# Two feed-forward layers on one core: where the projections stand in TensorE's order, and in which banks

## The edit

On TensorE `attn_out` is called two batches ahead, as the last call of a batch, and no longer after the first hidden pair of the batch before; `centred` and `variance` come one place earlier among the hidden pairs; the down projection is made in two parts, tiles 0 and 1 before `spread_rstd` and tile 2 after it. The output projection has bank 0 of pA and the down projection bank 1, in all batches, and the waits follow. On VectorE `add_attn` comes at the head of a batch, `plus_epsilon` after the second product, and `h_norm` before the addition of the down projection; two scans of the recurrence and the quantisation of tokens come after that addition. On ScalarE the centred copies come before the second GELU.

```diff
--- before.py
+++ after.py
@@ -683,12 +683,12 @@
                     c = l * BATCH + b
                     if 1 <= b <= BATCH:
                         gelu(c - 1, 0)
+                    if 1 <= b < BATCH:
+                        centred_copies(b)
                     if l == 1 and 3 <= b:
                         second_part(b - 3)
                     if 1 <= b <= BATCH:
                         gelu(c - 1, 1)
-                    if 1 <= b < BATCH:
-                        centred_copies(b)
                     if c == 0:
                         input_factors()
                     if l == 1 and 3 <= b:
@@ -959,7 +959,7 @@
                     c = l * BATCH + b
                     dve.wait_ge(s("y_ps"), c + 1)
                     for p, v in halves:
-                        dve.tensor_tensor(xs[p, b, v], pA[p, c % 2, :], xs[p, b, v], ALU.add).then_inc(s("attn_added"), 1)
+                        dve.tensor_tensor(xs[p, b, v], pA[p, 0, :], xs[p, b, v], ALU.add).then_inc(s("attn_added"), 1)
 
                 def plus_epsilon(b):
 
@@ -1077,6 +1077,8 @@
                 for b in range(BATCH + 1):
 
                     c = l * BATCH + b
+                    if 2 <= b < BATCH:
+                        add_attn(b)
                     if 1 <= b <= BATCH:
                         hidden_product(c - 1, 0)
                     if c == 1:
@@ -1087,10 +1089,10 @@
                         statistics(b - 2)
                     if l == 1 and 3 <= b:
                         quant_b("tokens", b - 3)
-                    if 2 <= b < BATCH:
-                        add_attn(b)
                     if 1 <= b <= BATCH:
                         hidden_product(c - 1, 1)
+                    if 1 <= b < BATCH:
+                        plus_epsilon(b)
                     if c == 1:
                         recurrence(1)
                     if l == 1 and 3 <= b:
@@ -1099,27 +1101,25 @@
                         normalised(b - 2)
                     if 1 <= b <= BATCH:
                         hidden_product(c - 1, 2)
-                    if c == 1:
-                        recurrence(2)
-                        recurrence(3)
-                    if 1 <= b < BATCH:
-                        plus_epsilon(b)
-                    if l == 1 and 2 <= b < BATCH + 2:
-                        a = b - 2
-                        if a >= 2:
-                            dve.wait_ge(s("xqT_ps"), a - 1)
-                        quant_a("tokens", a, xn2[:, 4 * a:4 * a + 4, :].rearrange("p t d -> p (t d)"))
-                    if 1 <= b <= BATCH:
-                        dve.wait_ge(s("z_ps"), c)
-                        for p, v in halves:
-                            dve.scalar_tensor_tensor(xs[p, b - 1, v], pA[p, (c - 1) % 2, :], b2_sb[p, l:l + 1],
-                                                     xs[p, b - 1, v], ALU.add, ALU.add).then_inc(s("ffn_added"), 1)
                     if b < BATCH:
                         dve.wait_ge(s("rb_ps"), c + 1)
                         dve.wait_ge(s("cen_copied"), c + 1)
                         if c >= 2:
                             dve.wait_ge(s("a_ps"), 3 * (c - 1))
                         dve.tensor_tensor(h_norm[:, c % 2, :], pB[:, 1, :], d_cen[:, c % 2, :], ALU.mult).then_inc(s("h_done"), 1)
+                    if 1 <= b <= BATCH:
+                        dve.wait_ge(s("z_ps"), c)
+                        for p, v in halves:
+                            dve.scalar_tensor_tensor(xs[p, b - 1, v], pA[p, 1, :], b2_sb[p, l:l + 1],
+                                                     xs[p, b - 1, v], ALU.add, ALU.add).then_inc(s("ffn_added"), 1)
+                    if c == 1:
+                        recurrence(2)
+                        recurrence(3)
+                    if l == 1 and 2 <= b < BATCH + 2:
+                        a = b - 2
+                        if a >= 2:
+                            dve.wait_ge(s("xqT_ps"), a - 1)
+                        quant_a("tokens", a, xn2[:, 4 * a:4 * a + 4, :].rearrange("p t d -> p (t d)"))
                     if c == 0:
                         scaled_inputs()
                     if l == 1 and 1 <= b <= BATCH:
@@ -1338,10 +1338,10 @@
                     pe.wait_ge(s("oT_copied"), l * NT + (b + 1) * TPB)
                     if b == 0:
                         pe.wait_ge(s("raw_done"), (l + 1) * NT)
-                    if b >= 2:
-                        pe.wait_ge(s("ffn_added"), 2 * (c - 1))
+                    if c >= 1:
+                        pe.wait_ge(s("attn_added"), 2 * c)
                     for k in range(4):
-                        mm = pe.matmul(pA[:, c % 2, :], wow[l][:, k, :], o_all[:, k, b * SEQ:(b + 1) * SEQ],
+                        mm = pe.matmul(pA[:, 0, :], wow[l][:, k, :], o_all[:, k, b * SEQ:(b + 1) * SEQ],
                                        start=(k == 0), stop=(k == 3))
                     mm.then_inc(s("y_ps"), 1)
 
@@ -1396,12 +1396,16 @@
                     pe.matmul(pE[0:m, bank, :], w1g[l][:, o:o + m], h_norm[:, c % 2, :],
                               start=True, stop=True).then_inc(s("a_ps"), 1)
 
-                def ffn_out(b):
+                def ffn_out(b, parts):
                     c = l * BATCH + b
-                    for j, (o, m) in enumerate(HID_TILES):
+                    if 0 in parts and c >= 1:
+                        pe.wait_ge(s("ffn_added"), 2 * c)
+                    for j in parts:
+                        m = HID_TILES[j][1]
                         pe.wait_ge(s("hid_done"), 3 * c + j + 1)
-                        mm = pe.matmul(pA[:, c % 2, :], w2w[l][0:m, j, :], hid[0:m, j, :], start=(j == 0), stop=(j == 2))
-                    mm.then_inc(s("z_ps"), 1)
+                        mm = pe.matmul(pA[:, 1, :], w2w[l][0:m, j, :], hid[0:m, j, :], start=(j == 0), stop=(j == 2))
+                    if 2 in parts:
+                        mm.then_inc(s("z_ps"), 1)
 
                 def hidden_bias():
 
@@ -1543,36 +1547,33 @@
 
                 spread_rstd(0)
                 for b in range(BATCH):
-                    first, more = b < BATCH, b + 1 < BATCH
-
-                    second = l == 1 and 1 <= b <= BATCH
-                    if first:
-                        hidden(b, 0)
+                    more = b + 1 < BATCH
+
+                    second = l == 1 and 1 <= b
+                    hidden(b, 0)
                     if second:
                         summed_tokens(b - 1)
-                    if more and b >= 1:
-                        attn_out(b + 1)
-                    if first:
-                        hidden(b, 1)
                     if more:
                         centred(b + 1)
+                    hidden(b, 1)
                     if l == 1 and b >= 2:
                         quantised_tokens(b - 2)
-                    if first:
-                        hidden(b, 2)
                     if more:
                         variance(b + 1)
+                    hidden(b, 2)
                     if second:
                         normalised_tokens(b - 1)
-                    if first:
-                        ffn_out(b)
+                    ffn_out(b, (0, 1))
                     if second:
                         projection(b - 1, 0)
                     if more:
                         spread_rstd(b + 1)
+                    ffn_out(b, (2,))
                     if second:
                         values(b - 1)
                         projection(b - 1, 1)
+                    if b + 2 < BATCH:
+                        attn_out(b + 2)
```

## The program it belongs to

```python
def _layer(x, wqkv, qs, ksc, wo, lg, lb, w1, b1, w2, b2):
    ...
    o = local_attention(q, k, v)
    o = o.transpose(0, 2, 1, 3).reshape(b, n, INNER)
    x = x + o @ wo                                   # output projection
    h = shift_token(x)
    mu = h.mean(-1, keepdims=True)
    var = h.var(-1, keepdims=True)
    h = (h - mu) / jnp.sqrt(var + 1e-05) * lg + lb
    h = h @ w1 + b1                                  # hidden
    a, g = jnp.split(h, 2, axis=-1)
    h = a * jax.nn.gelu(g, approximate=False)
    x = x + h @ w2 + b2                              # down projection
    return x
```

## The kernel as it stood

| what | before |
|---|---|
| median of 3 runs | 679.93 us (677.32 to 680.01) |
| the profiled execution's own time | 682.46 us |
| its span | 680.6 us |
| mean granted TensorE clock | 0.955 |
| busy: TensorE, VectorE, ScalarE, GpSimd | 592.5, 538.2, 413.8, 386.2 us |
| layer 0: first hidden product of batches 0, 1, 2, 3 starts at | 174.83, 189.48, 206.73, 222.32 us |
| layer 1: the same | 388.18, 403.28, 420.69, 443.04 us |
| layer 1's successor: first score product (L1588) | 459.03 us |

### Its profile

One profiled execution on the slowest core, in us unless ns is written; L12 is line 12 of the kernel. 1 busy time (PEld: TensorE's weight loads), 2 busy tenths in 40 slices (PEclk: granted clock), 3 DMA queues, 4 the chain that ended last, 5 costly groups with the idle time before them and its releaser, 6 DMA issues. The chain is left out here.

```text
span 680.6 us, 13933 instructions
## 1 busy us (share of the span) xinstructions
PE 592.5 (87%) x5417; PEld 343.0 (50%) x5417; DVE 538.2 (79%) x836; ACT 413.8 (61%) x709; POOL 386.2 (57%) x326
## 2 busy tenths in 40 slices
PE   3899999988898878999988899886988999999985
PEld 1366666665444435666656545433533555545432
DVE  6899999995665589999997257888779998976722
ACT  3589899886411348899996313243335666656762
POOL 5889999960130197999993222440116777653331
PEclk9899999999789979999999899898895999999999
DMA  5400000000000000000000000142230000000010
GB/s 175 130 15 1 2 1 2 1 2 1 14 33 1 0 0 1 2 2 2 1 2 2 0 1 0 47 121 56 56 95 2 1 3 3 4 1 3 2 50 16
DMA packets 17053, 14.62 MB, mean 21 GB/s; under 512 B 6066, under 2 KB 15068, under 8 KB 16988
## 3 DMA queue, kind: packets, MB, share of 16 engines
q1 hardware_dynamic: 16988, 13.73, 7.0%
HBM read 6.19 MB, written 1.05 MB: 11 GB/s over the span
## 5 line engine op out<-in xcount | busy, mean ns | idle before, releaser
L403 POOL TENSOR_TENSOR arena<-arena 128x512 f32<-128x512 f32 x64 | 110.8, 1752 | 32.3 <-issue 21.2
L414 POOL TENSOR_TENSOR rn<-ss,mhalf 128x16 f32<-128x16 f32 x32 | 102.2, 3195 | 2.7
L752 ACT ACTIVATE arena<-pB 128x512 f32<-128x512 f32 x156 | 75.8, 528 | 28.5 <-PE pB L1622 26.6
L485 POOL TENSOR_SCALAR_AFFINE_SELECT arena<-arena 128x256 f32<-128x256 f32 (+1 forms) x96 | 49.2, 537 | 75.1 <-ACT arena L752 62.8
L427 POOL TENSOR_TENSOR rst<-var,mhalf 128x4 f32<-128x4 f32 x8 | 9.0, 1123 | 95.7 <-DVE var L970 95.7
L1194 DVE TENSOR_REDUCE nm<-pA 128x2 f32<-128x1024 f32 (+1 forms) x64 | 50.6, 810 | 7.8 <-PE pA L1595 4.8
L1642 PE MATMUL pE<-arena 128*9 128x256 f32 (+2 forms) x640 | 49.2, 385 | 3.6 <-DVE xs L1218 3.0
L591 ACT ACTIVATE arena<-pC,b1e_sb 128x512 f32<-128x512 f32 (+1 forms) x24 | 16.4, 683 | 57.8 <-PE pC L1392 57.8
L1463 PE MATMUL pB<-identf,arena 128*128 128x128 f32 x256 | 34.7, 279 | 18.5 <-DVE arena L1007 18.5
L1463 PEld LDWEIGHTS pB<-identf,arena 128*128 128x128 f32 x256 | 27.8, 141 | 43.6 <-DVE arena L1007 42.1
L1622 PE MATMUL pB<-arena 64*128 64x512 bf16 (+2 forms) x220 | 44.6, 325 | 4.6 <-ACT arena L752 4.0
(11 more groups left out here) (233 smaller groups left out, 1503.5 us busy)
## 6 DMA issues: line engine op xcount, KB each, us to landing
arena<-arena SPq DMA_DIRECT2D x48, 128.0 KB, 2.5
arena<-wqkv SPq DMA_DIRECT2D x2, 768.0 KB, 4.4
x_tok<-x SPq DMA_DIRECT2D x4, 256.0 KB, 5.7
out<-lru_out SPq DMA_DIRECT2D x4, 256.0 KB, 2.4
arena<-w SPq DMA_DIRECT2D x2, 341.0 KB
rope_sb<-rope SPq DMA_DIRECT2D x1, 512.0 KB, 6.2
arena<-wo SPq DMA_DIRECT2D x2, 256.0 KB
arena<-w SPq DMA_DIRECT2D x4, 64.0 KB
```

The source lines that it names most:

```text
L403: pool.tensor_tensor(ropeA[:, v].rearrange("p (h d) -> p h d", h=HEADS), raw[:, g % 2, v].rearrange("p (h d) -> p h d", h=HEADS), table[:, ...
L414: pool.tensor_tensor(rn[:, g % 2, :], ss[:, g % 2, :], mhalf[:, :], ALU.pow).then_inc(s("rn_done"), 1)
L485: pool.affine_select(v, v, [[0, v.shape[1]], [1, P]], ALU.is_ge, zero, base=0, channel_multiplier=-1).then_inc(s("e_masked"), 1)
L752: act.activation(slot[:, a, lo:hi], pB[:, a, 0:hi - lo], ACT.Exp).then_inc(s("e_done"), 1)
```

## On the chip

Run time went up by 1.6%.

The changed kernel took 690.88 us as the median of 4 runs (689.75 to 693.02), the kernel before 679.97 us beside it: a ratio of 1.0156 with an interval of 1.0128 to 1.0184. It is 1.6% slower, and 17.4 us above the forecast. The page of after, its parts 1 and 2: span, busy time, and the granted clock in 40 slices.

A forecast was written before the change was run, and what follows sets the result against it. The prediction took TensorE's order to set the pace in both feed-forward stages. From 679.9 us it took 2.3 for layer 0 and 4.1 for layer 1, giving 673.5 us, range 668.5 to 677.5.

The forecast's parts named there:

- Batch 3 stays. The later stage starts earlier by the same amount.: Layer 1's last batch keeps its time; the stage after the feed-forward starts earlier by the 4.1 us saved in layer 1.
- 17 was forecast: Batch 2 of layer 1: from 22.3 us to 17, the memset collision gone and 3.6 us of projection moved out.
- idle for about 5 us behind the weights' quantisation: Layer 0: VectorE quantises weights until 194.34 before adding the projection; centring waits for that, TensorE idle about 5 us.
- layer 0 was to save 2.3 us: Layer 0 in all: 2.3 us saved, batch 2's centring product starting hardly earlier and the later ones gaining.
- its rival: Additions and early epsilon wait cost each batch 1 us, the weights' quantisation wait lowers TensorE's clock: 684 us; slower 0.07.
- 2.1 us a batch: Middle batches of layer 0: both TensorE waits, 0.61 and 1.46 us, go away.
- 0.61 us at the centring product: Layer 0: TensorE waits 0.61 us because the output projection's sum is made only while the next hidden tile runs.
- 1.46 at the next batch's first hidden product: Layer 0: TensorE waits 1.46 us, since VectorE drains the down projection before multiplying by the spread deviations.
- Batch 0 was to end 1.2 us later: Layer 1: batch 0 to 1 saves about 2.2 us, 3.6 us of projection done ahead; batch 1's first hidden product 1.2 later.
- nearly full: Batch 1 of layer 1 was called nearly full; no separate saving was given for it.
- The memset no longer meets the scalar operation: Layer 1, batch 2: memset overlaps VectorE's 2.97 us scalar operation, TensorE waits 2.71 us; projection ends earlier, so collision should go.
- Layer 1 was to save 4.1 us: Layer 1 in all: batch 2 from 22.3 us to 17, less 1.2 before it, 4.1 us saved.

## Looking back

### Why the prediction was wrong

The forecast was 673.5 us, and the changed kernel took 690.88, against 679.97 before.

- **The main cause.** The change moved the quantisation of a batch's tokens on VectorE from behind the third hidden product to behind the addition of the down projection. In the old place it filled time in which VectorE waited for TensorE (in batch 2 VectorE is idle 3.10 us in the changed kernel, and 0.59 with the block in its old place); in the new one its 2.95 us stand ahead of the sum of the batch, on which TensorE waits (3.39 and 3.33 us). With this block alone put back, the changed kernel took 681.64 us, 9.2 us less and within 0.3% of the kernel before timed beside it (680.6); with this block alone moved in the kernel before, that one took 684.71 us against 680.6. That is 9.2 of the 17.4 us by which the forecast missed.
- **The step that failed: "Batch 3 stays. The later stage starts earlier by the same amount."** Batch 3 of layer 1 went from 15.99 to 19.84 us, and what follows the feed-forward from 221.57 to 225.17. The forecast followed TensorE's order and did not price the block that the same diff moved on VectorE. Behind batch 1 the output projection of batch 3 runs on TensorE and covers the block, so that TensorE does not wait for the sum; behind batches 2 and 3 there is no such projection left, since there is no batch 4 or 5. The same block also took 2.2 us of batch 2: 19.20 us, and 17.00 with it put back, where 17 was forecast.
- **Layer 0: right in the wait, wrong in the sum.** The forecast had TensorE idle for about 5 us behind the weights' quantisation, and 5.28 were measured; yet layer 0 was to save 2.3 us and lost 0.9. The 2.3 us came without a sum and did not set that wait against what the layer had to give: all of TensorE's idle time in layer 0 was 4.5 us before (0.79, 0.78, 1.46 and 1.46) and is 5.5 after (5.28 and 0.23). The wait also has a price behind it. TensorE's granted clock was 0.51 in the 5.0 us after it, the level of 1.2 GHz, and three pairs of products began 1.87, 1.70 and 1.47 us apart and not about 0.9, some 2.4 us. The Trainium skill says in "TensorE: Matmul & The Clock Gate", section "What's actually happening", that the throttled state is the default and that activity releases it; the trace agrees, with 1.00 ahead of the wait and 0.51 behind it. The prediction had named the lower clock only in its rival. But the trace of before has such a stretch too, at 0.52 from 189.48 to 193.00 us, some 1.7 us, and the changed kernel has none at that place; TensorE is busy 52.7 us in layer 0 before and 52.6 after. So between these two traces it is the idle time that makes the loss. In the trace of the kernel before with its tokens' block moved, whose layer-0 code is the same, that stretch ran at 1.00 and layer 0 took 55.24 us and not 57.18, so the loss is 0.9 us against one trace and 2.9 against the other. With the quantisation of the weights spread over earlier places the kernel took 686.93 us, 4.0 us less.
- **The waits of the middle batches: one right, one counted in vain.** The forecast was 2.1 us a batch, from 0.61 us at the centring product and 1.46 at the next batch's first hidden product. Batch 2 of layer 0 went from 15.59 to 10.56 us while eight products of the projection left it (0.43 us apart, 3.4 in all), so some 1.6 us were saved. The 1.46 us are gone. The 0.61 us were an idle time of the weight load alone, which the prediction read as one of TensorE: in the trace of before the centring product started at 213.71, 0.86 us behind the pair at 212.85, as pairs at full clock do; after the change the load still waits 0.69 us.
- **Layer 1, batches 0 and 1, and the memset: close.** Batch 0 was to end 1.2 us later and ended 1.4 later with the projection done ahead (the forecast's own terms, 3.6 less 2.2, give 1.4); batch 1 was called nearly full and went from 17.41 to 17.26. The memset no longer meets the scalar operation, which took 0.17 us and not 2.97. Layer 1 was to save 4.1 us and lost 1.9; with the tokens' block put back it saved 3.9 (66.92 us against 70.85).
- **Part of the gap is in code that did not change.** In the two traces the stages of unchanged code before the last feed-forward differ by 1.5 and 2.7 us. At one place in each, TensorE's clock fell in the trace of after. Its windows there:

```profile
core 0: us, PE busy (x) PEld busy (x) DVE busy (x) ACT busy (x) POOL busy (x), PEclk, DMA share, GB/s
...
140.00:143.00 3.00, 0.91 (x5) 0.59 (x5) 3.00 (x4) 2.79 (x5) 3.00 (x2) 0.94 0.00 0
143.00:146.00 3.00, 3.00 (x38) 2.63 (x36) 1.69 (x3) 1.75 (x4) 2.92 (x3) 0.50 0.00 0
...
361.00:364.00 3.00, 3.00 (x32) 2.67 (x34) 2.18 (x3) 1.52 (x4) 2.92 (x3) 0.51 0.00 0
```

TensorE was 2.09 us idle in front of the same products (at 142.4 after, 142.6 before); only after did the clock then fall to 0.50, against 1.00 in the trace of before. Each fall lengthened its stage by 1.6 us: from these products to the next one that waits long for VectorE 19.1 us pass in the trace of after (142.41 to 161.46, 360.90 to 379.97) and 17.5 in the trace of before (142.63 to 160.12, 357.61 to 375.10). Of the six kernels traced, the four with the new order show the longer time (18.9 to 19.1 us) in six of their eight places, and the two with the old order in one of four. A kernel can have it in one layer and not in the other, so it does not follow strictly from the change; whether the new order makes it more frequent stays open. The 9.8 us that the moved block costs by the stages of the traces (2.2 in batch 2, 4.0 in batch 3, 3.6 in the rest) leave this code out.

With both quantisations out of the way, the tokens' back in its old place and the weights' spread, the kernel took 676.68 us, 0.6% below before and 3.2 us above the forecast of 673.5. In its trace the feed-forwards of the two layers saved 2.6 and 4.4 us (57.18 to 54.59 and 70.85 to 66.48), about what was forecast, while attention in layer 1, whose code did not change, took 158.88 us and not 156.17. What else the last 3.2 us are made of is not shown.

### What to carry to other kernels

When an engine's order is changed, list every block that changes its place on the other engines too, and ask for each what it was hiding under and what now stands behind it; the blocks that the change is not about are the ones to check. Check the last iterations by themselves: a lookahead of two batches leaves two batches in which nothing covers what was moved. Set a new wait of TensorE against all the idle time that the stage had before, and price it with the products that follow at the lower clock, not with the wait alone.

### What the runs showed of the hardware

VectorE's operations with two operands in SBUF took longer beside a GpSimd operation that reads SBUF. The two sums took 2.35 us beside GpSimd's addition, and 1.41 us beside a memset in the run with the tokens' block put back. GpSimd's addition took 1.64 us beside the sums and 1.26 beside VectorE operations with one of their operands in PSUM. Two scans took 4.59 us beside GpSimd's quantisation of the weights and 2.34 without it; there GpSimd's operation had started first and took 2.55 us as elsewhere. The Trainium skill states this in "SBUF — State Buffer", section "Who interferes with whom": an instruction of VectorE with two inputs in SBUF contends with a GpSimd instruction that reads SBUF, not with one that only writes. These rows agree. So a move of VectorE's work can lengthen it by what it newly runs beside: of TensorE's 3.39 us in batch 3, 0.9 us is the longer sum (2.35 - 1.41).

A memset did hold up another kind of operation: the scalar operation on 128x4 elements took 2.97 us in the kernel before and ended at 430.04, where the memset ended at 430.01, and 0.17 us where none ran beside it.
